# Attention and a mixture of experts on one core: the shared stage, the first block loads and the last norms reordered

**Profile.** How to read it: one execution, slowest core, us unless ns; L and a number is a source line. 1 busy time by engine, 2 the same in 40 slices (tenths; PEclk the granted TensorE clock), 3 DMA queues, 4 the chain that set the end, 5 groups by cost and what they waited for, 6 DMA issues and landing times.

```text
span 1116.6 us, 17506 instructions
## 1 busy us (share of the span) xinstructions
PE 1064.9 (95%) x5689; PEld 931.4 (83%) x5689; DVE 451.7 (40%) x987; ACT 384.1 (34%) x713; POOL 574.1 (51%) x567
## 2 busy tenths in 40 slices
PE   7999999999999999999899999999999999999990
PEld 6888888888888887777689999999999999999980
DVE  5355334336643346843333323333232333222235
ACT  4234322234432224222133333333333333333335
POOL 4120400022021025177899959967398894688671
PEclk9999999999999999999899999999999999999995
DMA  6200365620024995178866696655355664699977
GB/s 209 93 22 1 104 226 188 223 89 10 1 87 164 339 328 153 39 263 289 292 186 184 167 240 177 181 145 163 116 171 179 180 171 131 138 221 222 203 141 208
DMA packets 90722, 185.41 MB, mean 166 GB/s; under 512 B 12433, under 2 KB 41105, under 8 KB 89489
## 3 DMA queue, kind: packets, MB, share of 16 engines
q10 hardware_dynamic: 26400, 87.69, 23.4%
q1 hardware_dynamic: 47600, 58.59, 18.6%
q0 software_dynamic: 16640, 38.02, 15.2%
HBM read 136.03 MB, written 89.98 MB: 202 GB/s over the span
## 4 chain that ended last, share of the span: by engine, by line
PE 82%; issue 7%; DVE 4%; DMA 3%; POOL 3%; ACT 1%; ACTq 0%; SPq 0%; DVEq 0%; POOLq 0%
PE ps L1267 74%; PE ps L1608 3%; PE ps L1623 2%; DMA raw<-in_L_ffn_w_shared_dram 1%; PE ps L1399 1%; POOL acc L489 1%; POOL R L468 1%; DVE bst L1253 1%; POOL R L466 1%; DMA acc<-_attn_hidden_states_dram 1%; PE ps L1273 1%; PE ps L1433 1%; DMA expert_rows_dram<-scratch 0%; DVE R L905 0%; DVE scratch L1181 0%
## 5 line engine op out<-in xcount | busy, mean ns | idle before, releaser
L1267 PE MATMUL ps<-R 128*128 (+2 forms) x4683 | 1008.1, 369 | 15.1 <-DVE R L905 13.4
L1267 PEld LDWEIGHTS ps<-R 128*128 128x128 f32 (+1 forms) x4683 | 819.5, 189 | 132.4 <-issue 18.9
L905 DVE TENSOR_TENSOR R<-ps,R 128x512 fp32r<-128x512 f32 (+1 forms) x282 | 182.0, 651 | 423.2 <-ACT R L849 257.0
L505 POOL TENSOR_TENSOR R<-raw,R 128x352 fp32r<-128x352 f32 (+2 forms) x165 | 171.3, 1038 | 12.9
L503 POOL TENSOR_TENSOR R<-raw,ones 128x352 fp32r<-128x352 f32 (+2 forms) x165 | 139.6, 846 | 73.7 <-PE ps L1267 62.7
L466 POOL TENSOR_TENSOR R<-raw,ones 128x512 fp32r<-128x512 f32 x27 | 31.1, 1152 | 266.7 <-PE ps L1267 214.7
L578 POOL DMA_INDIRECT acc<-expert_rows_dram,pos x64 | 98.7, 1543 | 19.8 <-issue 18.3
L587 ACT ACTIVATE R<-ps 128x512 fp32r<-128x512 f32 x124 | 70.4, 596 | 95.2 <-PE ps L1433 46.2
L830 ACT ACTIVATE R<-ps 128x512 fp32r<-128x512 f32 x79 | 47.4, 600 | 152.0 <-PE ps L1608 143.2
L859 ACT ACTIVATE scratch<-ps,small 128x512 f32<-128x512 f32 x79 | 54.5, 689 | 100.7 <-PE ps L1267 78.7
L545 POOL DMA_INDIRECT sorted_tokens_dram<-acc,pos x64 | 64.9, 1014 | 41.9 <-DVE pos L1158 22.7
(11 more groups left out here) (138 smaller groups left out, 503.0 us busy)
## 6 DMA issues: line engine op xcount, KB each, us to landing
raw<-in_L_ffn_w_routed_dram SPq DMA_DIRECT2D x128, 176.0 KB, 2.7
R<-sorted_tokens_dram ACTq DMA_DIRECT2D x79, 260.0 KB, 3.2
sorted_tokens_dram<-_attn_hidden_states_dram ACTq DMA_DIRECT2D x5, 4095.0 KB, 15.0
expert_rows_dram<-scratch ACTq DMA_DIRECT2D x79, 256.0 KB, 4.0
raw<-in_L_ffn_w_routed_dram SPq DMA_DIRECT2D x32, 256.0 KB, 2.7
acc<-_attn_hidden_states_dram SPq DMA_DIRECT2D x24, 256.0 KB, 4.3
raw<-in_L_attn_c_attn_w_dram SPq DMA_DIRECT2D x18, 256.0 KB, 6.2
acc<-shared_rows_dram POOLq DMA_DIRECT2D x16, 256.0 KB, 13.5
```

The source lines that it names most:

```text
L505: nc.gpsimd.tensor_tensor(lo, src, hi.bitcast(f32), ALU.subtract).then_inc(fw_lo, 1)
L905: nc.vector.tensor_tensor(dst, src, hi.bitcast(f32), ALU.subtract).then_inc(done, 1)
L1267: ins = nc.tensor.matmul(dst, lhs(a), rhs(b_), start=first and i == 0, stop=last and i == 2)
```

**Timings so far.**

| | before |
|---|---|
| median of 3 runs | 1117.59 us (1115.64 to 1118.3) |
| profiled execution, time | 1118.34 us |
| profiled execution, span | 1116.6 us |
| TensorE busy | 1064.9 us, 95% |
| VectorE busy | 451.7 us, 40% |
| ScalarE busy | 384.1 us, 34% |
| GpSimd busy | 574.1 us, 51% |
| granted TensorE clock, mean | 0.983 |

**Task.**

```python
x = layernorm(x + attention(x))
scores = sigmoid(x @ gate_w.T) + gate_b
weights, indices = top_k(scores, 4)
weights = weights / weights.sum(-1)
shared_out = silu(x @ w1_shared) * (x @ w3_shared) @ w2_shared
h3 = silu((x @ w1_routed[e]) * (x @ w3_routed[e]))
routed_out = sum over the 4 experts of weight * (h3 @ w2_routed[e])
x = layernorm(x + shared_out + routed_out)
```

**Modification.** In the shared stage VectorE's steps and the ranks on TensorE change places around the dispatch, and a sixth staging buffer is used. On ScalarE the loads of the first two blocks and the copy of block 0's input stand earlier, the store of the last shared rows later; on TensorE the last down product stands after block 0's transposes. The loads of blocks 1 to 7 wait for as many scatter groups as their expert can be in, with thresholds that VectorE writes to a table and ScalarE reads into registers. GpSimd's gathers wait for the landing of the stores they need, by counts from the same table. The last norms run in five groups instead of eight pairs, with the next group's first statistics taken ahead, and ScalarE's wait for the last stores stands behind them.

```diff
+        STAGED = [0, 4, 5, 0, 1, 4, 5, 0, 0, 1, 2, 4, 0, 1, 2, 3]
...
-        NORM_PAIRS = [(t, t + 1) for t in range(0, TILES, 2)]
+        NORM_GROUPS = [(0, 2), (2, 6), (6, 10), (10, 14), (14, 16)]
...
             for k in range(TOPK):
-                e = NE - TOPK + k
-                last = pool.value_load(tab[0:1, MAXB + 1 + e:MAXB + 2 + e], min_val=1, max_val=MAXB + 1)
-                pool.wait_ge(y_cp, last + 1)
+                stored = [pool.value_load(tab[0:1, at:at + 1], min_val=16, max_val=16 * (MAXB // 2 + 1))
+                          for at in (Y_AT + k, Y_AT + TOPK + k)]
+                pool.wait_ge(y_st[0], stored[0])
+                pool.wait_ge(y_st[1], stored[1])
...
             def load_block(b):
-                if b < TOPK:
-                    act.wait_ge(sc_st[b], 16 * TILES)
-                else:
+                if b == 0:
+                    act.wait_ge(tab_ok, 1)
+                    act.wait_ge(sc_st[0], 16 * TILES + 16)
+                if 0 < b < EARLY:
+                    landed = [act.value_load(tab[0:1, SC_AT + EARLY * k + b:SC_AT + EARLY * k + b + 1], min_val=16,
+                                             max_val=16 * TILES + 16) for k in range(min(b, TOPK - 1))]
+                    for k, r in enumerate(landed):
+                        act.wait_ge(sc_st[k + 1], r)
+                        nc.scalar.activation(gate[:, TOPK * b + k:TOPK * b + k + 1], ones[:, :], ACT.Copy).then_inc(warm_ok, 1)
+                elif b == EARLY:
+                    for k in range(1, TOPK):
+                        act.wait_ge(sc_st[k], 16 * TILES + 16)
+                if b >= 4:
                     act.wait_ge(w_ok, b - 3)
                     act.wait_ge(xr_ps, b - 3)
...
-                act.wait_ge(*((u3_mm, b) if b else (o_mm, SHU)))
+                act.wait_ge(*((u3_mm, b) if b else (o_mm, SHU - 1)))
...
-            act.wait_ge(tab_ok, 1)
+            shared_hi(8)
+            shared_hi(9)
             load_block(0)
+            shared_silu(10)
+            shared_hi(10)
+            shared_store(2)
             load_block(1)
-            shared_store(NBLK - 1)
+            shared_silu(11)
+            shared_hi(11)
+            block_x_hi(0)
             act.wait_ge(ys_init, 16 * (TOPK + 1))
-            load_block(2)
-            block_x_hi(0)
             for b in range(MAXB + 1):
                 if b < MAXB:
                     block_h1(b)
+                if b == 0:
+                    shared_store(NBLK - 1)
+                    load_block(2)
...
-            for b in range(MAXB - 2, MAXB):
-                act.wait_ge(y_st[b % 2], 16 * (b // 2 + 1))
-            nc.scalar.activation(warm[:, :], ones[:, :], ACT.Copy).then_inc(y_cp, 2)
-
-            for n, pair in enumerate(NORM_PAIRS):
+            nc.scalar.activation(warm[:, :], ones[:, :], ACT.Sqrt).then_inc(warm_ok, 1)
+
+            for n, (t0, t1) in enumerate(NORM_GROUPS):
...
+            for s in range(2):
+                act.wait_ge(y_st[s], 16 * ((MAXB + 1 - s) // 2))
...
+                shared_mul(3)
+                shared_mul(4)
...
                     if nb == 0:
-                        shared_mul(3)
+                        shared_lo(1)
+                    if nb == 1:
+                        shared_mul(5)
+                    if nb == 3:
+                        shared_lo(2)
...
             router_choice(2)
+            shared_mul(0)
             router_choice(3)
-            shared_mul(0)
+            shared_lo(0)
             shared_mul(1)
             shared_mul(2)
-            shared_lo(0)
             dispatch()
-            shared_mul(4)
-            shared_lo(1)
-            shared_mul(5)
-            shared_lo(2)
...
             block_x_lo(0)
             block_weight(0)
+            evacuate(NBLK - 1)
...
+            out_stats(*NORM_GROUPS[0])
+            for n, (t0, t1) in enumerate(NORM_GROUPS):
+                norm_variance(slice(t0, t1), TILES + t1)
+                if n + 1 < len(NORM_GROUPS):
+                    ahead, end = NORM_GROUPS[n + 1]
+                    out_stats(ahead, ahead + 1)
+                norm_factors(BATCH + n + 1, slice(t0, t1))
+                if n + 1 < len(NORM_GROUPS):
+                    out_stats(ahead + 1, end)
...
-                project(u, SW1, UNIT_BANKS[u][0], between)
-                project(u, SW3, UNIT_BANKS[u][1]).then_inc(h_mm, 1)
+                project(u, SW1, UNIT_BANKS[u][0])
+                project(u, SW3, UNIT_BANKS[u][1], between).then_inc(h_mm, 1)
...
-            hidden(4, ranks_at(2))
+            hidden(4, ranks_at(3))
...
             down(9)
             down(10)
-            down(11)
...
             block_x(0)
-            pe.wait_ge(ev_ok, TILES)
+            down(11)
             before = None
             for b in range(MAXB + 1):
+                if b == 1:
+                    pe.wait_ge(ev_ok, TILES)
```

More of the change, by code:

```diff
@@ L58, in post_ln_attention_moe_kernel @@
     INIT_COPIES = -(-MAXB * P // INIT_ROWS)
+    EARLY = 8
+    Y_AT = MAXB + 1 + NE
+    SC_AT = Y_AT + 2 * TOPK
+    TAB_N = SC_AT + EARLY * (TOPK - 1)
     x_tiles = hidden_states.rearrange("b (t p) d -> (b t) p d", p=P)
@@ L101, in post_ln_attention_moe_kernel @@
         warm = sb("warm", [P, 1])
+        gate = sb("gate", [P, EARLY * TOPK])
         stat = sb("stat", [P, 8, TILES])
@@ L107, in post_ln_attention_moe_kernel @@
         pos = sb("pos", [P, TILES * TOPK], i32)
-        tab = sb("tab", [1, MAXB + 1 + NE], i32)
+        tab = sb("tab", [1, TAB_N], i32)
         rows = accx[:, :].rearrange("p (t d) -> p t d", t=TILES)
@@ L182, in post_ln_attention_moe_kernel @@
         z = [small[:, s, 0:HPAD] for s in range(2)]
-        STAGED = [0, 4, 0, 4, 0, 1, 4, 0, 0, 1, 2, 4, 0, 1, 2, 3]
+        STAGED = [0, 4, 5, 0, 1, 4, 5, 0, 0, 1, 2, 4, 0, 1, 2, 3]
         def staged(t):
@@ L188, in staged @@
                 return small[:, :, 0:D // 2]
+            if STAGED[t] == 5:
+                return crow[:, :].rearrange("p (h n) -> p h n", h=2)
             return scratch[:, D * STAGED[t]:D * (STAGED[t] + 1)].rearrange("p (h n) -> p h n", h=2)
@@ L212, in post_ln_attention_moe_kernel @@
         cnt, nblk, cum_ex, cum_in = (bstf[:, NE * i:NE * (i + 1)] for i in range(4))
+        sc_need = crow[:, 0:EARLY * (TOPK - 1)].rearrange("p (k b) -> p k b", b=EARLY)
+        y_cnt = crow[0:1, 32:32 + 2 * TOPK].rearrange("p (s k) -> p s k", s=2)
+        y_cmp = small[0:1, 1, 0:TOPK * (MAXB + 1)].rearrange("p (k j) -> p k j", k=TOPK)
         wsum = stat[:, 0, 0:TPB]
@@ L263, in post_ln_attention_moe_kernel @@
         ev_ok = sem("ev_ok")
-        sh_st = [sem(f"sh_st{s}") for s in range(5)]
+        sh_st = [sem(f"sh_st{s}") for s in range(6)]
         g_ld = [sem(f"g_ld{t}") for t in range(TILES)]
@@ L359, in down_unit @@
             return UNITS.index(divmod(d, SHC))
-        E0_AT = {1: [0], 2: [1], 3: [2], 4: [3], 5: [4], 6: [5], 7: [6], 8: [7], 9: [8, 9], 10: [10]}
-        NORM_PAIRS = [(t, t + 1) for t in range(0, TILES, 2)]
+        E0_AT = {2: [0], 3: [1], 4: [2], 5: [3], 6: [4], 7: [5], 8: [6, 7], 9: [8], 10: [9, 10]}
+        NORM_GROUPS = [(0, 2), (2, 6), (6, 10), (10, 14), (14, 16)]
         block = ctx.enter_context(nc.Block())
@@ L535, in _ @@
             nc.gpsimd.memset(iota_j[:, 0:1], -1.0).then_inc(iota_ok, 1)
+            for k in range(TOPK):
+                nc.gpsimd.dma_start(lw[0:1, k:k + 1], cam_w0.rearrange("(a n) -> a n", a=1)).then_inc(sc_st[k], 16)
+            for k in range(TOPK):
+                pool.wait_ge(sc_st[k], 16)
             pool.wait_ge(xs_init, 16 * INIT_COPIES)
@@ L558, in _ @@
                 if e == NWS:
-                    for s in range(5):
+                    for s in range(6):
                         pool.wait_ge(sh_st[s], 16 * STAGED.count(s))
                     for k in range(TOPK):
-                        pool.wait_ge(sc_st[k], 16 * TILES)
+                        pool.wait_ge(sc_st[k], 16 * TILES + 16)
                     for t in range(TILES):
@@ L809, in _ @@
             shared_silu(9)
[L810 to L816, removed]
-            def load_block(b):
-                if b < TOPK:
-                    act.wait_ge(sc_st[b], 16 * TILES)
-                else:
+            def load_block(b):
+                if b == 0:
[11 more added lines that the diff above has]
+                if b >= 4:
                     act.wait_ge(w_ok, b - 3)
@@ L885, in _ @@
                     block_store(b - 1)
-            for b in range(MAXB - 2, MAXB):
-                act.wait_ge(y_st[b % 2], 16 * (b // 2 + 1))
-            nc.scalar.activation(warm[:, :], ones[:, :], ACT.Copy).then_inc(y_cp, 2)
-            for n, pair in enumerate(NORM_PAIRS):
-                tiles = slice(pair[0], pair[-1] + 1)
+            nc.scalar.activation(warm[:, :], ones[:, :], ACT.Sqrt).then_inc(warm_ok, 1)
+            for n, (t0, t1) in enumerate(NORM_GROUPS):
                 act.wait_ge(ve_ok, BATCH + n + 1)
```

(32 more changed lines are left out.)

**Estimate beforehand.** TensorE, busy 95% of the span, was taken to bound the kernel; its idle time and tail can be won. Terms: 6.5 + 5.5 + 6.3 - 3.5 = 14.8 us, so 1102.8 us, range 1097 to 1109 us.

**Outcome.** Faster: a run takes 1.0% less time than it did.

The changed kernel took 1105.47 us in the median of 4 runs (1105.09 to 1107.34), the kernel before 1117.72 us beside it: a ratio of 0.9897 with a 95% interval of 0.988 to 0.9914. The profiled execution has a span of 1103.3 us, 13.3 us shorter than that of before; the medians differ by 12.3 us.

The account below looks back on a forecast made before the run.

Parts of the forecast that it names:

- Shared stage: Shared stage on TensorE: waits of 2.27, 2.53 and 1.72 us for router, low part and staging buffer end, gaining 6.5 us.
- First block: Transition to block 0: its 5.39 us wait is covered by copying its input before the last stores, gaining about 5.5 us.
- Tail: After TensorE's last product: ScalarE's 4.93 us landing wait and part of eight 0.43 us gaps fall away, gaining about 6.3 us.
- Register loads in ScalarE's loads of the first blocks: Twelve register loads and twelve 0.20 us activations delay block 0's store and next copies: 3 to 4 us TensorE idle, once.
- The forecast's other side: First blocks: each register load costs about 2 us, ScalarE holds up TensorE some 22 us, 1121 us; chance of slower 0.04.
- the 1.4 us of the forecast: Scatters start about 1.4 us later, with weight splits behind them; the first expert's blocks should cover that.

**Why the prediction was right, and where its terms were off.**

The main cause of the gain is that TensorE no longer stands still in the shared stage and ahead of the first block: four waits of 2.27, 2.53, 1.72 and 5.39 us are gone, and the last shared product is done 10.1 us earlier and the first block starts 15.9 us earlier. Undoing only the early start of the first block, in a kernel without the register loads, cost 6.1 us (1096.55 to 1102.61 us). The shorter tail brings 7.5 us more; the register loads of the new block gates take 9 to 10 us back. The forecast, 1102.8 us from 14.8 us of net gain, was 2.7 us below the measured 1105.47 us, inside its range. The direction of each term held, and the mechanism of the shared stage, the first block and the register loads; the tail's cause was wrong, three sizes were off, and their errors partly cancelled. That is in part luck: with the measured loss of 10.1 us behind the first block in place of 3.5 us, and the other terms as forecast, the sum would have been 1109.4 us, just outside the range.

- Shared stage, forecast 6.5 us from three waits that new orders and a sixth staging buffer were to end. The waits went as forecast, but the last down product ended 10.1 us earlier. The mis-sized term left out the clock: in the kernel before, two stretches of 5 us behind the first two waits were granted 0.66 of full speed, a mixture of the 1.2 and 2.4 GHz levels, where the changed kernel shows 1.00. Twice 5 x 0.34 is 3.4 us of the missing 3.6 us. This is a reading of two traces: with the rank products alone put back to their earlier place, TensorE waited 2.53 us again, the stage became 2.7 us longer and the clock stayed at 1.00. How much of the 3.4 us belongs to the change, and how much to these two executions, stays open.
- First block, forecast 5.5 us from copying its input earlier: 5.8 us by the traces, 6.1 us by the times with the early start undone (4.4 us by the traces of that pair). Left out of the term: the products behind the wait ran slowly before, block 0's 24 in 5.91 us with 0.50 of the clock granted from 550 to 555 us; after, they follow without a gap at 1.00, in some 4.1 us by an estimate from the run of 36 (6.87 us) less the 12 down products at 0.228 us each (315 in 71.68 us).
- Tail, forecast 6.3 us: 7.5 us. The step that failed is its cause. It said that ScalarE's 4.93 us of waiting for the last store's landing falls away because the wait no longer stands ahead of the norms. With the wait alone put back the tail grew by only 0.4 us (20.9 to 21.3 us). With the gathers late as well it grew to 25.5 us, and the last store took 5.0 us to land instead of 2.0 us. What made the store land late was that gathers were still being issued beside it; GpSimd's new condition, which waits for the stores it needs and not for copies of two later blocks, ends the last gather's issue before the last store. With the gathers early, the moved wait is worth only those 0.4 us; the moved wait with late gathers was not run, so what it would gain by itself is open.
- Register loads in ScalarE's loads of the first blocks, forecast 3 to 4 us of loss once: this term was mis-sized most. From block 0 to the last product the changed kernel lost 10.1 us, net of some 1.8 us that block 0's faster products gained: waits of 4.59 us before block 1 (1.79 us before the change) and 5.17 us before block 3, and slow products behind both (12 in 3.88 us and 21 in 5.61 us, where a run at full clock took 2.16 and 4.25 us). With a constant wait in place of the loads the kernel took 1096.55 us, with the small activations kept 1095.78 us. Twelve loads in a row, with the waits on their values, cost ScalarE 6.6 us, 0.55 us each; two loads ahead of the copy of block 1's input, which the forecast did not count, cost 2.4 us. The Trainium skill, "Runtime: NRT & Kernel Launch", section "Instruction fetch mechanics", states about 200 ns per register for the register loads (TENSOR_LOAD) of a kernel's preamble; taken over to the twelve loads here, that is an estimated 2.4 us. The trace doesn't agree, with 6.6 us, and the measurement decides. The forecast's other side, 2 us for each load, was too high in turn.

The scatters started 0.6 us later (467.77 to 468.41 us), not the 1.4 us of the forecast, and the blocks covered it: no wait for weights appears on TensorE.

**What to carry to other kernels.**

Register loads on an engine that feeds the bottleneck have a price, and in a profile it shows only as idle time marked "issue": look there before adding them, and use a constant bound where one serves. (The constant here served for these inputs; loading the registers earlier, while ScalarE is free, was not run.) When a last transfer lands late, look first at what else is in flight beside it: with ScalarE waiting for the last store, earlier gathers were worth 4.2 us of the tail, and with them moving that wait only 0.4 us. Waits on TensorE can cost more than their length, since the products behind them may run at the lower clock: behind a wait of 5.17 us a run of 21 took 5.61 us instead of 4.25 us.

**What the runs showed of the hardware that was not expected.**

A register load on ScalarE with the wait on its value took 0.55 us on average in a row of twelve and 1.2 us in a pair, and none of it shows as busy time.

The granted clock doesn't fall in the same way behind the same wait. Ahead of its last nine products TensorE waited 2.17 us in several of these kernels, and the run then took 2.32 us at a granted clock of 1.00 in the changed kernel, but 3.87 us at 0.57 with a constant wait in place of the register loads:

```profile
1071.38 3.87 PE L1314 MATMUL ps<-R 128*128 x9 [2.17 <-DVE R L928]
```

The Trainium skill, "TensorE: Matmul & The Clock Gate", section "What's actually happening", says of the slow products at the start of a kernel that their number varies from run to run, since the window in which activity is watched runs freely. The two durations agree with a variation of this kind, here behind a wait inside the kernel. For single profiled executions this means that some 1.5 us (3.87 - 2.32 us) can come and go behind one such wait.

A store of 256 KB landed in 2.0 us when the last gather had been issued 6 us before it, and in 5.0 us with gathers still being issued beside it.
